# 16-head attention: scores as four products of 32 rows in four banks, inverse of the sums by logarithm and exponent on ScalarE

**Profiler page.** The page is one execution under the profiler, slowest core; times in us unless marked ns, Lnnn a source line. Parts: engine busy times, 40 slices in busy tenths (PEclk is TensorE's granted clock), DMA queues, the critical chain, the costliest instruction groups (busy, mean ns, idle before and its releaser), DMA issues.

```text
span 2031.1 us, 34550 instructions
## 1 busy us (share of the span) xinstructions
PE 1882.9 (93%) x11374; PEld 1577.2 (78%) x11374; DVE 1473.8 (73%) x2436; ACT 1058.5 (52%) x1915; POOL 714.0 (35%) x735
## 2 busy tenths in 40 slices
PE   7889996998999999999999999999998995997993
PEld 4679996776888888888888888888767995776993
DVE  4867776898777777777777777777765664896664
ACT  4347774445545555555554555555434772442771
POOL 3013342354543543543534434434002232342331
PEclk8999998999999999999999999999979998999997
DMA  4056663000100000000000000041105443003554
GB/s 122 1 163 184 192 193 107 2 2 32 32 16 31 31 15 31 30 16 31 22 25 31 15 31 31 15 143 38 44 1 167 150 123 107 1 2 107 170 143 138
DMA packets 113577, 138.93 MB, mean 68 GB/s; under 512 B 15332, under 2 KB 101606, under 8 KB 113504
## 3 DMA queue, kind: packets, MB, share of 16 engines
q1 hardware_dynamic: 105952, 121.70, 19.5%
q0 software_dynamic: 7552, 16.24, 2.7%
HBM read 117.22 MB, written 24.90 MB: 70 GB/s over the span
## 4 chain that ended last, share of the span: by engine, by line
PE 74%; DVE 15%; issue 4%; ACT 4%; DMA 2%; DVEq 1%; SPq 0%; ACTq 0%; POOL 0%; POOLq 0%; another core or an unknown queue 0%
PE ps L677 39%; PE ps L933 10%; PE ps L934 10%; PE ps L935 10%; DVE rden L1808 2%; PE ps L684 2%; DVE sc L1799 2%; ACT ps L1554 1%; DVE bn L1672 1%; DVE xs L1759 1%; ACT wsplit L1515 1%; PE ps L1133 1%; DVE lnx L1661 1%; PE ps L1092 1%; DVE wsplit L2126 1%
## 5 line engine op out<-in xcount | busy, mean ns | idle before, releaser
L677 PE MATMUL ps<-h_hi,wsplit 128*128 128x512 f32 (+3 forms) x2016 | 589.7, 350 | 1.8 <-DVE xT L1893 1.3
L677 PEld LDWEIGHTS ps<-h_hi,wsplit 128*128 128x128 f32 x2016 | 367.4, 188 | 48.4 <-DVE xT L1893 1.7
L677 PE MATMUL ps<-h_lo,wsplit 128*128 128x512 f32 (+3 forms) x1008 | 352.5, 350 | 0.0
L563 POOL TENSOR_TENSOR wsplit<-wraw,zero 128x256 fp32r<-128x256 f32 (+2 forms) x160 | 151.5, 964 | 500.0 <-PE ps L935 410.6
L1436 ACT ACTIVATE lnx<-ps 128x512 f32<-128x512 f32 x384 | 229.8, 599 | 107.2 <-PE ps L935 63.6
L677 PE MATMUL ps<-xTh,wsplit 128*128 128x256 f32 (+2 forms) x992 | 256.3, 312 | 15.4 <-DVE h_lo L2107 12.5
L1893 DVE TENSOR_TENSOR xT<-xT,ps 128x1024 f32<-128x1024 f32 x124 | 151.5, 1222 | 122.0 <-PE ps L677 122.0
L2107 DVE TENSOR_TENSOR h_lo<-ps,h_hi 128x256 fp32r<-128x256 f32 (+2 forms) x248 | 117.6, 474 | 154.2 <-ACT h_hi L1558 141.2
L1449 ACT ACTIVATE h_hi<-ps 128x512 fp32r<-128x512 f32 x256 | 152.7, 596 | 146.5 <-PE ps L677 145.2
L1445 ACT ACTIVATE h_act<-h_act 128x512 f32<-128x512 f32 x192 | 120.8, 629 | 207.5 <-DVE h_act L1871 207.4
L1880 DVE TENSOR_TENSOR ps<-h_act,ps 128x512 f32<-128x512 f32 x256 | 177.5, 693 | 44.9 <-PE ps L935 30.9
(11 more groups left out here) (288 smaller groups left out, 3676.0 us busy)
## 6 DMA issues: line engine op xcount, KB each, us to landing
wraw<-in_L_w SPq DMA_DIRECT2D x124, 512.0 KB, 3.6
wraw<-in_L_ffn_Wg SPq DMA_DIRECT2D x32, 256.0 KB, 2.7
wraw<-in_L_ffn_Wu SPq DMA_DIRECT2D x32, 256.0 KB, 3.0
wraw<-in_L_ffn_Wd SPq DMA_DIRECT2D x32, 256.0 KB, 3.6
x_tok<-lnx SPq DMA_DIRECT2D x12, 512.0 KB, 3.9
lnx<-y_tok SPq DMA_DIRECT2D x12, 512.0 KB, 6.1
y_tok<-lnx SPq DMA_DIRECT2D x3, 2048.0 KB, 13.9
wat<-in_attn SPq DMA_DIRECT2D x16, 256.0 KB, 4.8
```

Source lines behind the costliest of these rows:

```text
L563: return pool.tensor_tensor(out_, in_, zero[:, :].to_broadcast(shape), ALU.add)
L677: return pe.matmul(out_, lhsT, rhs, start=start, stop=stop)
```

**Starting point.**

| what | value |
|---|---|
| time, median of 3 | 2023.76 us (2023.22 to 2023.78) |
| profiled execution, its own time | 2032.88 us |
| its span | 2031.1 us |
| busy over the span | TensorE 93%, VectorE 73%, ScalarE 52%, GpSimd 35% |
| busy, 372 to 434 us (attention of block 1, 62 us) | TensorE 60.13, VectorE 56.86, ScalarE 31.59, GpSimd 31.09 us, granted clock 1.00 |
| VectorE in one step | bound 1.22, maxima 1.22, residual 0.47, reciprocal 1.75, product 0.42, statistics 0.42 us |
| ScalarE in one step | two query copies 0.63, two copies of transposed exponents 1.08, exponents 1.06 us |
| GpSimd in one step | subtraction 1.90, output bias 0.73 us |
| chain of waits, 388 to 412 us, by line | reciprocal L1808 27.9%, issue 21.0%, products L677 18.1%, bound L1799 15.0%, residual L1815 7.9% |

**Reference program.**

```python
x = x + tanh(g_xattn[1]) * L1_xattn(layernorm(x), ctx_1024, ctx_1024, mask, ...)

def L1_xattn(q, k, v, kv_mask, Wq, bq, Wk, bk, Wv, bv, Wo, bo):   # 16 heads
    qh = heads(q @ Wq.T + bq); kh = heads(k @ Wk.T + bk); vh = heads(v @ Wv.T + bv)
    score = einsum('bhqd,bhkd->bhqk', qh, kh) / sqrt(16)
    score = where(kv_mask[:, None, None, :], score, -10000.0)
    attn = softmax(score, axis=-1)
    out = einsum('bhqk,bhkd->bhqd', attn, vh)
    return merge(out) @ Wo.T + bo
```

**Patch.** The queries' transposed columns are cut into four strips of 32 rows (2 heads each) instead of two of 64 rows (4 heads each). A score product then has 32 rows and 128 columns of keys; the four strips of one half go to banks 0 to 3, in the upper half of each bank. Bank 0 so holds queries and scores, and the query product waits until the scores before have been bounded. Transposed exponents move to banks 4 and 5, values and sums to 6. The order of heads in the score tile follows the strips. The groups of turned activations use other banks, and their fourth copy stands ahead of the second query. The reciprocal of the sums on VectorE becomes a logarithm and an exponent with scale -1 on ScalarE, at the end of its step.

```diff
--- before.py
+++ after.py
@@ -28,7 +28,7 @@
 H, HD = 16, 16
 HC = P // HD
 PAIRS = H // 2
-STRIPS = 2
+STRIPS = 4
 SP_ROWS, SP_HEADS, SP_PAIRS = P // STRIPS, HC // STRIPS, HC // STRIPS // 2
 ER = 32
 VC = 2 * HD
@@ -235,8 +235,8 @@
             sem(f"p_{n}") for n in ("early", "up", "copy", "sum", "act", "h", "hi", "lo", "down", "y"))
         m_kv, m_kt, m_kblk, m_q, m_qt, m_s, m_min, m_max, m_sub, m_exp = (
             sem(f"m_{n}") for n in ("kv", "kt", "kblk", "q", "qt", "s", "min", "max", "sub", "exp"))
-        m_ptr, m_pt, m_av, m_rs, m_ot, m_proj, m_bo = (
-            sem(f"m_{n}") for n in ("ptr", "pt", "av", "rs", "ot", "proj", "bo"))
+        m_ptr, m_pt, m_av, m_ln, m_rs, m_ot, m_proj, m_bo = (
+            sem(f"m_{n}") for n in ("ptr", "pt", "av", "ln", "rs", "ot", "proj", "bo"))
         m_tab = sem("m_tab")
         in_moe, zeroed = sem("in_moe"), sem("zeroed")
         r_logits, r_sub, r_exp, r_mask, r_rank, r_idx = (sem(f"r_{n}") for n in ("logits", "sub", "exp", "mask", "rank", "idx"))
@@ -278,7 +278,7 @@
 
         block = ctx.enter_context(nc.Block())
         x_dram = a["x"].rearrange("b (t p) d -> p (b t) d", p=P)
-        TURN_BANK = {1: (6, 0, 6, 0), 2: (6, 3, 6, 3), 6: (6, 3, 6, 3)}
+        TURN_BANK = {1: ((6, 7), (0, 1)), 2: ((6, 7), (4, 5)), 6: ((6, 7), (4, 5))}
         LOGIT_BANK = {1: 2, 5: 4, 7: 4}
 
         def norm_no(n, g):
@@ -701,13 +701,13 @@
                     after(NG - 1)
 
             def turn_group(n, g):
-                bank = TURN_BANK[n][g]
+                banks = TURN_BANK[n][g % 2]
                 pe.wait_ge(ln_done, NT * n + GROUP * (g + 1))
                 if g >= 2:
                     pe.wait_ge(xt_done, NG * n + g - 1)
                 for t in range(GROUP):
                     for k in range(KD):
-                        last = pe.transpose(ps[:, bank + k, t * P:(t + 1) * P],
+                        last = pe.transpose(ps[:, banks[k], t * P:(t + 1) * P],
                                             lnx[:, g * GROUP + t, k * P:(k + 1) * P], ident[:, :])
                 last.then_inc(tr_done, 1)
 
@@ -846,7 +846,9 @@
                 turn_group(n, 1)
                 base = NT * m
 
-                def query(i):
+                def query(i, first=False):
+                    if not first:
+                        pe.wait_ge(m_min, base + i)
                     for c in range(KD):
                         for k in range(KD):
                             last = mm(ps[:, 0, c * P:(c + 1) * P], wat[:, 0, k, c * P:(c + 1) * P], xT[:, k, bass.ts(i, P)], k == 0, k == KD - 1)
@@ -859,7 +861,7 @@
                     for c in range(KD):
                         for r in range(STRIPS):
                             d = slice(r * SP_ROWS, (r + 1) * SP_ROWS)
-                            last = mm(ps[:, 1 + r, c * D:(c + 1) * D], qt[d, 0, c, :],
+                            last = mm(ps[:, r, D + c * P:D + (c + 1) * P], qt[d, 0, c, :],
                                       kblk[d, i // TB, c, r * SP_HEADS:(r + 1) * SP_HEADS, :], True, True)
                             if c == KD - 1:
                                 last.then_inc(m_s, 1)
@@ -867,7 +869,7 @@
                 def turn_probs(i, j):
                     pe.wait_ge(m_exp, base + i + 1)
                     for q in range(PAIRS):
-                        last = pe.transpose(ps[:, 3 + q // 4, (q % 4) * P:(q % 4 + 1) * P], sc[:, j, 2 * q:2 * q + 2, :], ident[:, :])
+                        last = pe.transpose(ps[:, 4 + q // 4, (q % 4) * P:(q % 4 + 1) * P], sc[:, j, 2 * q:2 * q + 2, :], ident[:, :])
                     last.then_inc(m_ptr, 1)
 
                 def values(i):
@@ -877,7 +879,7 @@
                             for j in range(PAIRS // KD):
                                 q = j // SP_PAIRS * (KD * SP_PAIRS) + c * SP_PAIRS + j % SP_PAIRS
                                 rows = slice(j * VC, (j + 1) * VC)
-                                last = mm(ps[rows, 5, at + c * P:at + (c + 1) * P], hones[:, :, :] if w is None else w[:, j, :], pt[:, q, :], True, True)
+                                last = mm(ps[rows, 6, at + c * P:at + (c + 1) * P], hones[:, :, :] if w is None else w[:, j, :], pt[:, q, :], True, True)
                     last.then_inc(m_av, 1)
 
                 def output(i):
@@ -893,6 +895,7 @@
                     if ahead:
                         query(i + 2)
                     else:
+                        pe.wait_ge(m_min, base + NT)
                         fill(0, 6)
                     turn_probs(i, j)
                     if not ahead:
@@ -903,11 +906,11 @@
                         output(i - 1)
                     values(i)
                 pe.wait_ge(xt_done, NG * n + 1)
-                query(0)
+                query(0, True)
                 turn_group(n, 2)
                 scores(0, True)
+                turn_group(n, 3)
                 query(1)
-                turn_group(n, 3)
                 scores(1)
                 pe.wait_ge(xt_done, NG * (n + 1))
                 fill(7, 32)
@@ -1291,7 +1294,8 @@
 
             def copy_group(n, g):
                 act.wait_ge(tr_done, NG * n + g + 1)
-                act.activation(xT[:, :, g * GT:(g + 1) * GT], ps[:, TURN_BANK[n][g]:TURN_BANK[n][g] + 2, :], ACT.Copy).then_inc(xt_done, 1)
+                low, high = TURN_BANK[n][g % 2]
+                act.activation(xT[:, :, g * GT:(g + 1) * GT], ps[:, low:high + 1, :], ACT.Copy).then_inc(xt_done, 1)
 
             def group_rstd(j, g):
                 four = slice(g * GROUP, (g + 1) * GROUP)
@@ -1381,8 +1385,14 @@
                 def probs(i):
                     act.wait_ge(m_ptr, base + i + 1)
                     for half in range(2):
-                        act.activation(pt[:, half * 4:(half + 1) * 4, :], ps[:, 3 + half, :].rearrange("p (q t) -> p q t", q=4),
+                        act.activation(pt[:, half * 4:(half + 1) * 4, :], ps[:, 4 + half, :].rearrange("p (q t) -> p q t", q=4),
                                        ACT.Copy).then_inc(m_pt, 1)
+
+                def inverse(i):
+                    act.wait_ge(m_av, base + i + 1)
+                    act.activation(rden[:, :, :], ps[:, 6, D:2 * D].rearrange("p (c t) -> p c t", c=KD), ACT.Ln).then_inc(m_ln, 1)
+                    act.wait_ge(m_ln, base + i + 1)
+                    act.activation(rden[:, :, :], rden[:, :, :], ACT.Exp, scale=-1.0).then_inc(m_rs, 1)
 
                 def step(i, j, queries=True, more=True):
                     if queries:
@@ -1390,12 +1400,13 @@
                     probs(i)
                     if more:
                         exps(i + 1, 1 - j)
+                    inverse(i)
                 copy_group(n, 0)
                 query(0)
                 copy_group(n, 1)
                 copy_group(n, 2)
+                copy_group(n, 3)
                 query(1)
-                copy_group(n, 3)
                 exps(0, 0)
                 step(0, 0)
                 with act.Fori(1, NT - 4, 2) as i:
@@ -1796,18 +1807,17 @@
                 def bound(i, j):
                     dve.wait_ge(m_s, STRIPS * (base + i + 1))
                     row_ = i // TB if layer == 1 else i
-                    dve.tensor_tensor(sc[:, j, :, :], ps[:, 1:3, :].rearrange("p c (h s) -> p (c h) s", h=HC),
-                                      bmask[:, bass.ds(row_, 1), :].to_broadcast([P, H, S2]), ALU.min).then_inc(m_min, 1)
+                    dve.tensor_tensor(sc[:, j, :, :].rearrange("p (r h) s -> p r h s", r=STRIPS),
+                                      ps[:, 0:STRIPS, D:2 * D].rearrange("p r (h s) -> p r h s", s=S2),
+                                      bmask[:, bass.ds(row_, 1), :].unsqueeze(1).to_broadcast([P, STRIPS, KD * SP_HEADS, S2]), ALU.min).then_inc(m_min, 1)
 
                 def maxima(i, j):
                     dve.wait_ge(m_min, base + i + 1)
                     dve.tensor_reduce(smax[:, j, :], sc[:, j, :, :], AX.X, ALU.max).then_inc(m_max, 1)
 
                 def heads(i):
-                    dve.wait_ge(m_av, base + i + 1)
-                    dve.reciprocal(rden[:, :, :], ps[:, 5, D:2 * D].rearrange("p (c t) -> p c t", c=KD)).then_inc(m_rs, 1)
                     dve.wait_ge(m_rs, base + i + 1)
-                    dve.tensor_tensor(ot[:, :, :], ps[:, 5, 0:D].rearrange("p (c t) -> p c t", c=KD), rden[:, :, :], ALU.mult).then_inc(m_ot, 1)
+                    dve.tensor_tensor(ot[:, :, :], ps[:, 6, 0:D].rearrange("p (c t) -> p c t", c=KD), rden[:, :, :], ALU.mult).then_inc(m_ot, 1)
 
                 def residual(i):
                     dve.wait_ge(m_proj, base + i + 1)
```

**Effect.** The kernel now needs 0.88% less time.

The changed kernel takes 2005.74 us (median of 4, 2005.14 to 2007.31) against 2023.77 us on the same chip. The ratio is 0.9912, 95% interval [0.9896, 0.9928]: 17.8 us less, between 14.6 and 21.0.

The account below looks back on a forecast made before the run. VectorE and TensorE were taken as nearly level, TensorE setting the step after the change. 15 us from steps plus 3 us at stage ends, less 0.5 us at starts, gave about 17.5 us net: 2006 us, range 1998 to 2018.

Parts of the forecast that it names:

- the step falls to about 4.7 us: Steady steps of both attention stages: without VectorE's 1.75 us reciprocal, TensorE sets the step, 5.23 us falling to about 4.7.
- the case in which only the scores' gain fails: Score products on TensorE get no shorter from four strips: step about 5.1 us, time about 2017 us; no separate chance given.
- The wait for the inverse: TensorE's output product waits for the reciprocal's result in each step; removing this wait was to free 0.1 to 0.2 us.
- The scores: TensorE's score products in each step: four row groups overlap their loads, so about 0.97 us becomes near 0.55, 0.4 less.
- The rival that ScalarE, working in order, would delay the query copies: Logarithm and exponent delay query and probability copies, 0.2 us more a step, scores gain nothing: 2028 us; slower had chance 0.05.
- 15 us of steps: Both attention stages: 28 full steps, each 0.55 us shorter, give 15 us.
- 3 us at the ends of the stages: Four last steps, where the reciprocal stands open between value and output product: about 0.7 us less each, 3 us.
- 0.5 us back at their starts: Stage starts: second query waits for a fourth copy, each query for bounding of the scores before; about 0.5 us lost.

**Why the prediction was right, and where it missed.**

**What bounds the steps.** The prediction held that VectorE with its reciprocal and TensorE are nearly level, that taking 1.75 us off VectorE leaves TensorE to set the step, and that the step falls to about 4.7 us. The step, from one query product to the next, measured 4.69 us, with every piece of the chain of waits TensorE's. This is the main cause of the gain: two limits lay close together and both were moved. With the inverse on ScalarE alone the step fell to 5.10 us and the kernel took 2014.6 us (ratio 0.9964); with the four strips alone the step stayed at 5.2 to 5.4 us and the time at 2022.6 us (ratio 1.0002); with both the step is 4.69 us and the time 2005.7 us (ratio 0.9912). The 10 us that the strips are worth can only be had once the reciprocal is off VectorE. The prediction had also named the case in which only the scores' gain fails: a step of 5.1 us and 7 us less time. The inverse alone is that case, with 5.10 us and 7.3 us.

**The wait for the inverse.** It was put at 0.1 to 0.2 us a step. With the inverse alone moved, the interval from scores to output product is 1.06 us, and before it was 1.19 and 1.35 us in steps that take turns: 0.13 and 0.29, in the mean 0.21 us. The prediction had read one kind of step (5.23 us) and not the other (5.38): the mean of 13 was 5.32 us. That term was too small by 0.1 us a step.

**The scores.** They were put at 0.55 us instead of 0.97, and measured 0.65 instead of 1.06 us: both ends missed by 0.1 us, the difference (0.41 us) was as forecast. No row showed the 0.97 us. The mechanism, products in different row groups running side by side, had been read from two kinds of product that also differed in shape. It was shown by taking it away: the same sixteen part products, all in one row group, took 1.98 us and the kernel 2048.3 us (one run). The Trainium skill, "TensorE: Matmul & The Clock Gate", section "Why this matters for your kernels", says that a product of 32 rows alone takes as long as one of 128 and that the gain is tiles running at once. This case agrees on both: in one row group a part product of 32 rows takes 0.12 us, as do the query's of 128 rows (eight in 0.99 us), and over four groups the sixteen take 0.65 us instead of 1.98.

**The rival that ScalarE, working in order, would delay the query copies.** The prediction put it at 2028 us. With the logarithm taken twice, 0.42 us more of ScalarE in each step, the kernel took 2006.05 us and the step 4.69 us: the passes fall in the time in which TensorE makes the next queries and transposes, and the query copy still ends 0.06 us before TensorE starts the scores. ScalarE's two passes measured 0.38 and 0.42 us, where 0.49 was the bound.

**The sum.** Forecast were 15 us of steps, 3 us at the ends of the stages and 0.5 us back at their starts. Measured in the trace: 26 steps, 0.63 us less each in block 1 and 0.60 in block 3, are 15.9 us (28 had been counted; the first step of each stage is 4.12 us before and after); the ends gave 2.3 us a stage, 4.6 in all, instead of 3; the starts cost 0.47 us each, 0.9 in all, instead of 0.5. That is 19.6 us. The prediction had no term for what follows: behind the attention of block 1, 3.0 us are given back. The last steps of the stage, 2.3 us shorter, now bring its end under a GpSimd pass that holds up the normalisations (9.00 instead of 6.96 us), and TensorE, idle for 3.65 us instead of 1.62, comes back at a granted clock of 0.72. With that pass moved behind them the normalisations took 5.22 us, but the kernel 2004.1 us (ratio 0.9913), no less: TensorE then waited 3.52 us for the weights that the pass makes. So 16.6 us remain by the trace, and 17.8 [14.6, 21.0] were measured. That the forecast of 17.5 us came so close is in part luck: a gain too small by 2 us and a loss of 3 us left out nearly cancel.

**What stays open.** The scores of four strips took 0.67 us when they were issued strip by strip, against 0.65 half by half. In both traces the part products start in rounds of four, 13 and 7 ns apart; products of one row group started at least 0.1 us apart, so a round has one of each strip, which is not the program's order in the first case. What lets a later strip start ahead of the rest of an earlier one, no run shows. Of the 3.0 us behind block 1, 2.0 are there when TensorE starts the transposes and 1.0 comes up until the first product of the feed-forward; how much of this last is the clock was not taken apart.

**What to carry to other kernels.**

Before an engine is relieved, sum the next engine's intervals with their waits taken out: that sum, not the relieved engine's saving, is the new step, and a second change to that engine may be worth nothing alone and most of the gain together with the first. Look over more than one step, as a loop can have steps of two lengths. And look behind the stage: work that another engine starts near a stage's end may come to lie on what follows, once the last steps are shorter; here 2.3 us less in them cost 3.0 us behind them in block 1.

**What the runs showed of the hardware.**

- VectorE's reciprocal over 128x256 took 1.746 us; ScalarE's logarithm and exponent over the same took 0.383 and 0.417 us, 0.80 us together, on an engine that was idle half of the step.
- A normalisation on VectorE from SBUF to SBUF takes 0.40 us and took 2.44 us beside a GpSimd pass of 2.42 us. The Trainium skill, "SBUF — State Buffer", section "SBUF: two separate sides", says that VectorE, in a two-port mode or with two inputs in SBUF, and GpSimd share a pair of ports, which the one that starts first holds for its whole instruction while the other is blocked. The 2.44 us agree: that normalisation ended 0.14 us behind the pass. Which mode it ran in, no run shows. The other way round, GpSimd's pass grew to 4.47 us beside VectorE's work.
- After short bf16 filler products and 3.65 us of idling TensorE's granted clock was 0.72 in the mean over the next 6.2 us (between its levels of 1.2 and 2.4 GHz); after the same fillers and 1.62 us of idling it was 1.00.
- Eight score products of 32 rows over four row groups took 0.65 us, four of 64 rows over two 1.06 us, eight over one group 1.98 us. Twice the groups didn't halve the time.
